# Sinkhorn attention on one core: half tiles and row-tiled logits in the start-up of a head, three fresh tiles in every iteration

## What was changed

The passes work on half tiles (1024 columns, two banks) in three buffers. Pass A reads compact 64-row copies of q and k, held twice, in rows 0 to 63 and 64 to 127, and issues the two 64-row products of a half on the two halves of the array; the half maxima and half sums are combined afterwards. The spread-out `qq` and `kk` are projected inside pass A in four jobs, with v, whose bias is now one product for eight tiles. In pass B the row sums of tile t-2 follow the logits of tile t. The loop of the DMA queue is unrolled, and loads the next head's weights once v of this head is made; GpSimd doubles the weights. All six iterations of a period take three fresh tiles (before 3, 3, 3, 2, 3, 2), and the last three units of fresh logits stand behind the first three row sums. The diff, with the core of each changed function:

```diff
-REFRESHED = [range(0, 3), range(3, 6), range(6, 9), range(9, 11), range(11, 14), range(14, 16)]
+REFRESHED = [range(0, 3), range(3, 6), range(6, 9), range(9, 12), range(12, 15), range(13, 16)]
+LEAD = (0, 9, 10, 11) + 13 * (12,)
 PERIOD = len(REFRESHED)
 SHARE = 4
-ORDERS = {3: "hhhfhfhhpphpfhph", 2: "hhhhhhhppfhfphph"}
-SUM_AFTER = {3: (8, 10, 10, 11), 2: (4, 6, 7, 7)}
+ORDERS = {3: "hhhfhfhhpphpfhph"}
+SUM_AFTER = {3: (8, 10, 10, 11)}
...
+        RANGES = [(0, 1, 31), (31, 33, 31), (62, 65, 2)]
+        WLOADS = 6 + 4 * len(RANGES)
+        JOBS = 4
+        JOB_AFTER = (4, 8, 12, 16)
+        JOB_STORED_AFTER = (6, 10, 14, 18)
+        V_AFTER = (20, 22, 24, 26)
...
+            sp.sem_inc(out_free, 1)
+            for n in range(batches * heads):
+                b = n // heads
+                if n == 0:
+                    sp.dma_start(xT[:, :], xn_T[:, 0:SEQ]).then_inc(x_loaded, 16)
+                    load_head(0, 0)
+                if n + 1 < batches * heads:
+                    sp.wait_ge(v_made, n + 1)
                     sp.sem_inc(sp_steps, 1)
-                    for half in range(2):
-                        dst = head_out[bass.ds(n, 1), :, :].rearrange(
-                            "o d (k a n) -> a (o d) k n", k=2, a=2)[half]
-                        sp.dma_start(dst, outT[HD * half:HD * half + HD, :, :]).then_inc(out_written, 16)
-                    sp.wait_ge(out_written, 32 * (n + 1))
-                    sp.sem_inc(sp_steps, 1)
+                    load_head((n + 1) // heads, n + 1)
+                    if (n + 1) % heads == 0:
+                        sp.dma_start(xT[:, :], xn_T[:, (b + 1) * SEQ:(b + 2) * SEQ]).then_inc(x_loaded, 16)
+                sp.wait_ge(out_stored, n + 2)
+                sp.sem_inc(sp_steps, 1)
+                for half in range(2):
+                    dst = head_out[n:n + 1, :, :].rearrange("o d (k a n) -> a (o d) k n", k=2, a=2)[half]
+                    sp.dma_start(dst, outT[HD * half:HD * half + HD, :, :]).then_inc(out_written, 16)
+                sp.wait_ge(out_written, 32 * (n + 1))
+                sp.sem_inc(out_free, 1)
...
             def project(b, n):
                 pe.wait_ge(x_loaded, 16 * (b + 1))
                 pe.wait_ge(weights_loaded, 16 * WLOADS * (n + 1))
+                pe.wait_ge(dup_ready, 6 * (n + 1))
+                pe.wait_ge(out_stored, n + 1)
                 for c in range(NC):
-                    last = pe.matmul(banks[:, c, :], wq[:, :], xT[:, c * CH:(c + 1) * CH], start=True, stop=True)
-                last.then_inc(q_made, 1)
+                    last = pe.matmul(banks[:, c, :], wqd[:, :, :].rearrange("p a d -> p (a d)"),
+                                     xT[:, c * CH:(c + 1) * CH], start=True, stop=True)
+                last.then_inc(qd_made, 1)
                 for c in range(NC):
-                    last = pe.matmul(banks[:, NC + c, :], wk[:, :], xT[:, c * CH:(c + 1) * CH], start=True, stop=True)
-                last.then_inc(k_made, 1)
-                pe.wait_ge(q_stored, n + 1)
-                for t in range(NT):
-                    out = banks[:, t // 8, (t % 8) * HD:(t % 8) * HD + HD]
-                    pe.matmul(out, xT[:, t * P:(t + 1) * P], wv[:, :], start=True, stop=False)
-                    last = pe.matmul(out, ones[0:1, :], bv_row[:, :], start=False, stop=True)
-                last.then_inc(v_made, 1)
-
-            def logits(n, g, left, right):
-                pe.wait_ge(v_stored, n + 1)
-                pe.wait_ge(k_stored, n + 1)
-                for t in range(NT):
-                    if t >= 2:
-                        pe.wait_ge(exp_done, NT * g + t - 1)
-                    for c in range(NC):
-                        last = pe.matmul(banks[:, NC * (t % 2) + c, :], left[:, t * P:(t + 1) * P],
-                                         right[:, c * CH:(c + 1) * CH], start=True, stop=True)
-                    last.then_inc(logits_ready, 1)
+                    last = pe.matmul(banks[:, NC + c, :], wkd[:, :, :].rearrange("p a d -> p (a d)"),
+                                     xT[:, c * CH:(c + 1) * CH], start=True, stop=True)
+                    if c % 2:
+                        last.then_inc(kd_made, 1)
+
+            def job(n, k):
+                if k:
+                    pe.wait_ge(job_stored, JOBS * n + k)
+                else:
+                    pe.wait_ge(kd_stored, 2 * n + 2)
+                weights = wq if k < 2 else wk
+                for c in range(2):
+                    columns = slice((2 * (k % 2) + c) * CH, (2 * (k % 2) + c + 1) * CH)
+                    last = pe.matmul(banks[:, 6 + c, :], weights[:, :], xT[:, columns], start=True, stop=True)
+                last.then_inc(job_made, 1)
+
+            def v_tiles(first, count):
+                for t in range(first, first + count):
+                    if t % 8 == 0:
+                        pe.matmul(banks[:, 6 + t // 8, :], ones[0:1, :], bv_wide[:, :, :].rearrange("p a d -> p (a d)"),
+                                  start=True, stop=False)
+                    out = banks[:, 6 + t // 8, (t % 8) * HD:(t % 8) * HD + HD]
+                    last = pe.matmul(out, xT[:, t * P:(t + 1) * P], wv[:, :], start=False, stop=(t % 8 == 7))
+                return last
+
+            def pass_a(n):
+                pe.wait_ge(qd_stored, n + 1)
+                for m in range(2 * NT):
+                    t, half = m // 2, m % 2
+                    if m < 2:
+                        pe.wait_ge(kd_stored, 2 * n + m + 1)
+                    if m >= 3:
+                        pe.wait_ge(a_done, 2 * NT * n + m - 2)
+                    for c in range(2):
+                        rows = slice(HD * c, HD * c + HD)
+                        columns = slice((2 * half + c) * CH, (2 * half + c + 1) * CH)
+                        pe.matmul(banks[:, 2 * (m % 3) + c, :], qd[rows, t * P:(t + 1) * P], kd[rows, columns],
+                                  start=True, stop=True).then_inc(a_ready, 1)
+                    if m in JOB_AFTER:
+                        job(n, JOB_AFTER.index(m))
+                    if m in V_AFTER:
+                        if m == V_AFTER[0]:
+                            pe.wait_ge(job_stored, JOBS * (n + 1))
+                        v_tiles(2 * V_AFTER.index(m), 2)
+                v_tiles(8, 8).then_inc(v_made, 1)
 
             def turn_row(n):
                 pe.wait_ge(negpot_ready, n + 1)
-                for t in range(NT):
-                    c, k = t // 4, t % 4
-                    last = pe.matmul(banks[32 * c:32 * c + 1, 0, k * P:(k + 1) * P], negpot[:, t:t + 1],
-                                     ident[:, :], start=True, stop=True)
-                last.then_inc(row_made, 1)
-                pe.wait_ge(row_stored, n + 1)
+                for k in range(4):
+                    for c in range(NC):
+                        pe.matmul(banks[32 * c:32 * c + 1, 4, k * P:(k + 1) * P], negpot[:, NC * c + k:NC * c + k + 1],
+                                  ident[:, :], start=True, stop=True).then_inc(row_made, 1)
+
+            def pass_b(n, wdone):
+                for m in range(2 * NT):
+                    t, half = m // 2, m % 2
+                    if m < 2:
+                        pe.wait_ge(row_stored, NC * n + 2 * half + 2)
+                    if m >= 3:
+                        pe.wait_ge(b_done, 2 * NT * n + m - 2)
+                    for c in range(2):
+                        columns = slice((2 * half + c) * CH, (2 * half + c + 1) * CH)
+                        last = pe.matmul(banks[:, 2 * (m % 3) + c, :], kk[:, t * P:(t + 1) * P], qq[:, columns],
+                                         start=True, stop=True)
+                    last.then_inc(b_ready, 1)
+                    if half and t >= 2:
+                        pe.wait_ge(w_ready, wdone + t - 1)
+                        rowsum(t - 2, t == 2, False)
+                for j in (NT - 2, NT - 1):
+                    pe.wait_ge(w_ready, wdone + j + 1)
+                    last = rowsum(j, False, j == NT - 1)
+                last.then_inc(rowsum_ready, 1)
 
...
-                for lu, (r, j, c) in enumerate(units(u)):
-                    fresh_logits(i, done, lu, j, c)
+                todo = list(enumerate(units(u)))
                 for k, (how, j) in enumerate(order(u)):
+                    for lu, (r, jj, c) in todo[LEAD[k]:LEAD[k + 1]]:
+                        fresh_logits(i, done, lu, jj, c)
                     pe.wait_ge(w_ready, wdone + k + 1)
...
             def project(n):
-                act.wait_ge(bias_scaled, n + 1)
-                act.wait_ge(q_made, n + 1)
-                act.activation(qq[:, :], flat(banks, 0, NC), ACT.Identity, bias=bq_scaled[:, :],
-                               scale=HD ** -0.5).then_inc(q_stored, 1)
+                act.wait_ge(bias_scaled, 3 * (n + 1))
+                act.wait_ge(qd_made, n + 1)
```

(177 more changed lines are left out.)

22 lines of the change are left out of this document (3 added, 19 removed).

## The program it belongs to

```python
q, k, v = (proj(Wq, bq), proj(Wk, bk), proj(Wv, bv))          # (2, 8, 2048, 64) each
logits = jnp.einsum('bhqd,bhkd->bhqk', q, k) / jnp.sqrt(jnp.float32(D))
def body(_, la):
    la = la - logsumexp(la, axis=-1, keepdims=True)
    la = la - logsumexp(la, axis=-2, keepdims=True)
    return la
log_alpha = jax.lax.fori_loop(0, N_ITERS, body, logits)       # N_ITERS = 20
attn = jnp.exp(log_alpha)
out = jnp.einsum('bhqk,bhkd->bhqd', attn, v)
```

## Where the time went without the edit

| what | value |
|---|---|
| time, median of 2 runs | 14329.28 us (14329.23 to 14329.33) |
| the profiled execution: its own time, its span | 14331.6 us, 14329.8 us |
| busy PE / DVE / ACT / POOL | 83% / 70% / 52% / 42% of the span |
| mean granted TensorE clock | 0.895 of full speed |
| first q projection of the first and of the 16th head | 1448.7 us and 13396.2 us, so 796.5 us a head |
| one head: output eviction starts | 5420.98 us |
| one head: first q projection / first pass A logits / first pass B logits | 5431.22 / 5457.34 / 5536.76 us |
| one head: first logarithm of row sums | 5626.18 us |
| four successive iterations, by the starts of the row update on DVE: 3, 2, 3, 2 fresh tiles | 28.0, 30.2, 28.0, 31.9 us |
| TensorE idle before the q projection, on the DMA of bv_row | 10.28 us |

### One profiled run, no edit

One profiled execution on the slowest core, in us unless ns is written; L12 is line 12 of the kernel. 1 busy time (PEld: TensorE's weight loads), 2 busy tenths in 40 slices (PEclk: granted clock), 3 DMA queues, 4 the chain that ended last, 5 costly groups with the idle time before them and its releaser, 6 DMA issues. The chain is left out here.

```text
span 14329.8 us, 173620 instructions
## 1 busy us (share of the span) xinstructions
PE 11905.2 (83%) x58306; PEld 4030.9 (28%) x58306; DVE 10095.3 (70%) x15770; ACT 7459.4 (52%) x12723; POOL 6043.3 (42%) x1803
## 2 busy tenths in 40 slices
PE   6666888888888888888888888878888888888887
PEld 2223323222222223232322223232322222232323
DVE  7777685858677685858576785858586776858584
ACT  2222464646455564646465564646464555646463
POOL 3333262626345362626354352626263453626263
PEclk6666999999998999989899999999999999999997
DMA  0000000000000000000000000000000000000001
GB/s 13 5 5 5 5 1 3 1 3 1 3 1 3 1 1 3 1 3 1 3 1 6 1 1 3 1 3 1 3 1 3 1 3 1 1 3 1 3 1 38
DMA packets 39714, 48.08 MB, mean 3 GB/s; under 512 B 10532, under 2 KB 31534, under 8 KB 37422
## 3 DMA queue, kind: packets, MB, share of 16 engines
q1 hardware_dynamic: 38742, 35.38, 0.8%
HBM read 20.68 MB, written 14.68 MB: 2 GB/s over the span
## 5 line engine op out<-in xcount | busy, mean ns | idle before, releaser
L392 DVE SCALAR_TENSOR_TENSOR f_expo<-f_expo,f_banks 128x2048 f32<-128x2048 f32 x2832 | 6411.4, 2272 | 326.6 <-ACT f_ub L296 326.1
L446 POOL TENSOR_TENSOR f_expo<-f_expo,f_ub 128x2048 f32<-128x2048 f32 x1216 | 5530.1, 4583 | 2217.6 <-ACT f_ub L296 2217.6
L212 PE MATMUL f_banks<-f_expo,f_w 128*1 128x512 f32 x38912 | 4531.8, 613 | 579.7 <-DVE f_w L388 490.8
L221 PE MATMUL f_banks<-f_qq,f_kk 128*128 128x512 f32 x6528 | 3196.4, 645 | 43.3 <-DVE f_qq L378 30.9
L301 ACT ACTIVATE f_expo<-f_expo,f_floor 128x2048 f32<-128x2048 f32 x1216 | 2432.2, 2000 | 1062.4 <-POOL f_expo L446 1056.7
L307 ACT ACTIVATE f_expo<-f_banks,f_expbias 128x512 f32<-128x512 f32 x3264 | 2224.0, 689 | 304.2 <-PE f_banks L221 199.6
L442 POOL TENSOR_TENSOR f_expbias<-f_expbias,f_lntotal 128x3 f32<-128x3 f32 (+1 forms) x304 | 59.4, 195 | 4891.1 <-ACT f_lntotal L288 4891.1
L212 PEld LDWEIGHTS f_banks<-f_expo,f_w 128*1 128x1 f32 x38912 | 902.5, 84 | 4156.8 <-issue 2332.8
L346 DVE TENSOR_REDUCE f_negmax<-f_banks 128x1 f32<-128x2048 f32 x512 | 1173.5, 2292 | 1217.3 <-PE f_banks L197 1217.3
L221 PEld LDWEIGHTS f_banks<-f_qq,f_kk 128*128 128x128 f32 x6528 | 1296.6, 205 | 1927.5 <-issue 1276.9
L282 ACT ACTIVATE f_expo<-f_banks,f_expbias 128x2048 f32<-128x2048 f32 x512 | 1007.1, 1967 | 1375.5 <-DVE f_expbias L349 1375.5
(11 more groups left out here) (188 smaller groups left out, 5809.7 us busy)
## 6 DMA issues: line engine op xcount, KB each, us to landing
head_out<-f_outT SPq DMA_DIRECT2D x32, 256.0 KB, 3.3
o_heads_T<-head_out SPq DMA_DIRECT2D x8, 1024.0 KB, 10.7
m_x_tok<-in_x SPq DMA_DIRECT2D x8, 256.0 KB, 2.7
xn_T<-m_xnT SPq DMA_DIRECT2D x8, 256.0 KB, 2.0
partial<-m_fin SPq DMA_DIRECT2D x8, 256.0 KB, 2.2
f_xT<-xn_T SPq DMA_DIRECT2D x2, 1024.0 KB, 5.1
o_base<-partial SPq DMA_DIRECT2D x8, 256.0 KB, 3.5
out<-o_done SPq DMA_DIRECT2D x8, 256.0 KB, 2.3
```

Of the source, the lines that this page charges most:

```text
L212: last = pe.matmul(banks[32 * c:32 * c + 1, 7, :], w[:, j:j + 1], expo[:, j, c * CH:(c + 1) * CH], start=first, stop=last_one)
L221: pe.matmul(banks[:, 4 + lu % 3, :], kk[:, j * P:(j + 1) * P], qq[:, c * CH:(c + 1) * CH], start=True, stop=True).then_inc(unit_ready, 1)
L392: dve.scalar_tensor_tensor(out=expo[:, j, :], in0=expo[:, j, :], scalar=FAST_FLOOR, in1=flat(banks, 0, NC), op0=ALU.max, op1=ALU.mult, acc ...
L446: pool.tensor_tensor(expo[:, j, :], expo[:, j, :], ub[:, :], ALU.mult).then_inc(product_ready, 1)
```

## Measured

The kernel now needs 7.1% less time.

The changed kernel takes 13310.75 us (13309.09 to 13312.41, two runs); the ratio to the kernel before is 0.9289, with a 95% interval of 0.9249 to 0.9329. That is 1018 us less, where 1450 were forecast, and outside the range of 12650 to 13200.

| stretch of one head | before, us | forecast, us | after, us |
|---|---|---|---|
| output eviction to first pass A logits | 36.4 | 8 | 8.2 |
| pass A, to its last exponential | 71.8 | 46 | 58.5 |
| from there to first pass B logits | 7.7 | 8 | 3.9 |
| pass B and row sums, to the first logarithm | 89.4 | 75 | 80.9 |
| sum of the start-up | 205.2 | 137 | 151.5 |

A forecast was written before the change was run, and what follows sets the result against it. The 16 heads, 796.5 us each, were taken to bound the time. Savings of 68 us in start-up and 26 in iterations make 94 a head, 1500 over 16, less about 50: 12880 us, range 12650 to 13200.

The forecast's parts named there:

- the front: Head start-up, output eviction to first pass A logits: weights already there and v deferred, 7 us instead of 36, 28 us saved.
- Pass A: Start-up: row tiling halves PE's logits, jobs and v return 14; PE 43 and DVE 39 set about 46 us, 26 saved.
- The row tiling: Pass A: it halves PE's logits to about 29 us.
- Pass B: Start-up: full-height logits need 55.5 us of PE plus 14 of row sums; 75 instead of 89 to first logarithm, 14 saved.
- The turn between the passes: Start-up, turn of the potentials between pass A and pass B: stays at 8 us.
- The third fresh tile: Iterations: removes one DVE pass of 2.27 us; the two short iterations of six fall from 30.2 and 31.9 to 27.8.
- the interleaving of fresh logits and row sums: Iterations: the other four of each six gain some 0.5 us; with the third tile 8 in six, 26 a head.
- the paired products of pass A might run one after the other: Milder rival, pass A: paired products do not overlap, costing 29 us a head, 13340 us; no chance stated.
- fuller iterations might be throttled to a clock of 0.7: Rival, iterations: 26.1 us of TensorE work becomes 37, about 150 us more a head, 15650 us; given little chance.
- 50 us for losses over all heads: Whole kernel: about 50 us taken off the 1500 us gain for clock losses and unseen waits.

## Looking back

### Why the gain was 1018 us and not 1450

**Main cause of the gain: the start-up of a head.** It fell from 205.2 to 151.5 us, by 54 us, and with the old iterations put back the kernel still took 13456.5 us, 873 less than before. The largest piece is the front, from output eviction to first pass A logits: 36.4 to 8.2 us. In the kernel before, TensorE waited 10.28 us there for the weights and then took 6.25 instead of 3.67 us for the q projection under a low clock: about 12 of the 28 us, an estimate from the two traces. The other 16 are v's products and the wait for their store, which were put off into pass A. With the weights of the changed kernel, three times as many transfers, loaded late again, the kernel took 13577.1 us, 17.8 us a head more. The forecast said 28 us for this step, and it was right.

**Pass A: the step that failed.** The forecast took the fuller of two engines, 43 us of TensorE and 39 of DVE, and set 46 us; it took 58.5. With half tiles in three buffers, no engine's sum sets the pass. Each half goes through products, maximum and exponential in turn, and its buffer comes back after 3.72 us, 1.24 us a half: with jobs and v taken out of the pass it ran at that pace, and took 43.4 us. The 15 us between are the jobs (the projections of the spread-out q and k) and v, which the forecast had counted as TensorE's time beside DVE's. Four halves and a job took 7.76 us, against 5.0 for four halves, and DVE stood still for 2.8 us of them: some 11 us for four jobs. The other 4 are v, and with it a lower clock of TensorE: over the 10 us from v's first product the granted clock was between 0.54 and 0.83 in each of the 16 heads, and in one of them two halves took 3.79 us instead of 1.9. So TensorE's own sum was too small as well: it was busy for about 49 us of the pass, not 43. With the jobs six halves apart instead of four, and v in four halves in a row behind them, a job still added 2.5 us, the clock was 0.54 over 15 us at v, and the kernel took 13347.9 us, no gain. Still, it is better to have them inside: ahead of the pass they cost 23 us, and the kernel took 13470.8 us. This term was 12.5 us a head too hopeful. The row tiling itself did what the forecast said: a half costs TensorE 0.95 us where a full-height one costs 1.91.

**Pass B: right direction, too large by 6 us a head.** The forecast added logits and row sums on TensorE, 4.3 us a tile; it took 4.79. In ten of the 16 heads pass B was a further 3 us longer than in the one of the table: in those the first three halves of logits took 8.4 us, not 5.42, and in one of them the clock over these halves was read, 0.50. The bound is a loop of waits, since the first half's exponential must wait for the second half's maximum. With the row sums moved into four groups, tiles without any row sum still took 4.79 us, the groups' own time came on top, and the kernel took 13429.0 us. The row sums fit inside the loop one tile at a time, 0.97 us in a wait of 1.09: they are nearly free there, which is why this part gained 8.5 us all the same.

**The turn between the passes: better than forecast.** 3.9 us instead of 7.7; no gain was forecast. In the changed kernel the turning products took 1.05 us at a granted clock of 1.00, in the kernel before 4.30 us at 0.50. No run isolates this.

**Iterations: half the forecast.** The third fresh tile was said to save 26 us a head with the interleaving; the mean iteration fell from 29.58 to 28.89 us, 13 us a head. The step that failed is the interleaving of fresh logits and row sums. It was counted as a gain of 0.5 us in four iterations of six, 6 us a head, and is a loss of 6: it made the kernel 93 us slower (13310.8 against 13217.4 without it), as row sums and logits in turns cost TensorE about 0.3 us a pair, and it has no slack left when its clock is low. At full clock the iteration lasted the same with and without it (28.08 and 28.02 us); with a low clock at its start it lasted 29.48 and 28.51 us. These 12 us are nearly all of the 13 that are missing. The third tile alone is worth 239 us, 15 a head, where some 20 were counted. The 27.8 us set for its iterations lie a little below what such an iteration took even in the kernel before, 28.0 us, where the trace has TensorE wait 0.48 us for DVE in it.

The Trainium skill's page TensorEngine Tiling (Array Packing), section Key Properties, says that a change of tiling mode drains TensorE. The trace agrees in so far as a switch costs time: between full-size logits, a row sum of four one-column products takes 0.97 instead of 0.87 us, and the unit behind it 1.06 instead of 0.86. About 0.1 us of this also shows where TensorE has only waited for ScalarE and switched nothing: of the two records of a unit the second then starts 0.54 instead of 0.43 us after the first.

**The rivals.** That the paired products of pass A might run one after the other, and that fuller iterations might be throttled to a clock of 0.7, were named as ways to end slower. Neither came: the pair takes half the time of a full-height pair, 0.95 us against 1.91, and the granted clock of two iterations was 0.94 and 1.00. That 13310.8 us lies close to the 13340 us given for pairs one after the other is chance; the missing time lies in the terms above. The forecast's 50 us for losses over all heads was too small to hold a step that was off by 12.5 us in each of 16.

**Left open:** how pass A's gain of 13 us a head divides between the row tiling, the half tiles and the third buffer, as no run takes one of them out; and what lowers TensorE's clock at v and at the start of pass B.

### What to carry to other kernels

When tiles go round a few buffers, look at the loop first: the latencies of all stations, divided by the buffers, against each engine's sum. In both passes here the loop was the larger and set the pace, and in pass A work put between was mostly added, not hidden. Work fits in for nearly nothing where an engine waits once in each turn and the work is shorter than the wait, as TensorE did for the row sums of pass B. Before two kinds of products are interleaved on TensorE, compare the waits they fill with what the switch costs in the trace, and do so at the low clock too.

### What the runs showed of the hardware

Two things were not expected. Switching between four side-by-side one-column products and full-size products costs some 0.1 us one way (a row sum in 0.97 instead of 0.87 us) and 0.2 us the other (a unit in 1.06 instead of 0.86) at fp32 and 512 columns. And the clock at the start of an iteration isn't the same each time, although TensorE waits 1.38 us ahead of each. The stretches behind two such waits, columns as above:

```profile
5001.00:5005.00 4.00, 4.00 (x10) 1.57 (x7) 2.86 (x3) 3.42 (x8) 1.51 (x1) 0.64 0.00 0
...
5031.00:5035.00 4.00, 3.97 (x9) 1.48 (x9) 2.86 (x3) 4.00 (x11) 2.02 (x1) 1.00 0.00 0
```

The first nine units took 9.69 us in the one and 8.29 us in the other, and the iterations 29.48 and 28.08 us. 0.64 is a mean of a stretch in which TensorE stood part of the time at the lower of its two levels, 1.2 GHz, and part at 2.4. No run here shows what picks the iterations where it falls.
